# Time mixing: exponents from one difference per pair on VectorE and ReLU on ScalarE, in place of four GpSimd subtractions a batch

**Profiler page.** How to read it: one execution, slowest core, us unless ns; L and a number is a source line. 1 busy time by engine, 2 the same in 40 slices (tenths; PEclk the granted TensorE clock), 3 DMA queues, 4 the chain that set the end, 5 groups by cost and what they waited for, 6 DMA issues and landing times. The chain is left out here.

```text
span 4082.0 us, 82259 instructions
## 1 busy us (share of the span) xinstructions
PE 3280.0 (80%) x26708; PEld 2537.5 (62%) x26708; DVE 2597.8 (64%) x6210; ACT 2176.6 (53%) x6836; POOL 1706.3 (42%) x1427
## 2 busy tenths in 40 slices
PE   3499999999999999999999893888725549559885
PEld 1277777877787778777777671666512226347653
DVE  5378777777787778877877455522129989663220
ACT  2377767776776677767777580222215439303221
POOL 0033333333333333333333220588838855218887
PEclk9699999999999999999999896798867769759887
DMA  1222322222222222222322213133330000302333
GB/s 47 86 69 71 77 73 72 77 70 70 69 69 69 70 69 69 69 70 71 80 75 70 64 37 95 28 40 41 42 61 0 0 6 27 109 11 39 41 41 36
DMA packets 512767, 232.76 MB, mean 57 GB/s; under 512 B 217937, under 2 KB 488145, under 8 KB 512338
## 3 DMA queue, kind: packets, MB, share of 16 engines
q1 hardware_dynamic: 467138, 193.72, 18.5%
q0 software_dynamic: 45056, 33.59, 6.3%
q10 hardware_dynamic: 144, 0.07, 0.0%
HBM read 149.44 MB, written 77.86 MB: 56 GB/s over the span
## 5 line engine op out<-in xcount | busy, mean ns | idle before, releaser
L894 POOL TENSOR_TENSOR gd_delta_d<-gd_delta,gd_end_decay 128x512 f32<-128x512 f32 x128 | 187.3, 1483 | 969.1 <-DVE gd_delta L1011 968.9
L626 PE MATMUL gd_W<-gd_w_all,gd_ht 128*128 128x512 f32 x512 | 273.0, 658 | 39.4 <-POOL gd_ht L882 18.9
L914 POOL TENSOR_TENSOR gd_v_s<-gd_v_s,gd_minus_root_k 128x512 f32<-128x512 f32 x128 | 130.5, 1041 | 343.5 <-DVE gd_minus_root_k L961 343.5
L945 DVE TENSOR_TENSOR_SCAN gd_decay<-gd_alpha,gd_four_ident 128x512 f32<-128x512 f32 x128 | 248.6, 1943 | 4.1 <-PEq L685 4.1
L626 PE MATMUL gd_Y<-gd_w_all,gd_ht 128*128 128x512 f32 x512 | 242.3, 596 | 2.7 <-ACT gd_v_s L777 2.7
L1635 POOL DMA_INDIRECT out_x<-moe2x_made,moe2x_token x128 | 212.0, 1656 | 41.3 <-issue 37.5
L1635 POOL DMA_INDIRECT moe_acc<-moex_made,moex_token x128 | 212.1, 1657 | 40.9 <-issue 38.1
L817 ACT ACTIVATE gd_sq_o<-gd_o 128x128 f32<-128x128 f32 x512 | 152.1, 298 | 115.0 <-DVE gd_o L1028 89.9
L1765 DVE TENSOR_TENSOR moe2x_biased<-moe2x_down,moe_b_all 128x512 f32<-128x512 f32 x32 | 22.1, 692 | 292.3 <-PE moe2x_down L1684 292.3
L1765 DVE TENSOR_TENSOR moex_biased<-moex_down,moe_b_all 128x512 f32<-128x512 f32 x32 | 22.1, 692 | 289.5 <-PE moex_down L1684 289.5
L1624 POOL DMA_INDIRECT m_X<-moe_rows,moe2x_token x128 | 131.9, 1030 | 170.7 <-DVE moe2x_token L1757 132.0
(11 more groups left out here) (452 smaller groups left out, 10019.4 us busy)
## 6 DMA issues: line engine op xcount, KB each, us to landing
gd_alpha<-alpha_dram SPq DMA_DIRECT2D x64, 512.0 KB, 3.8
neg_dram<-gd_neg_lt SPq DMA_DIRECT2D x128, 256.0 KB, 3.1
gd_inv<-inv_dram SPq DMA_DIRECT2D x64, 512.0 KB, 4.3
gd_inv_t<-inv_dram SPq DMA_DIRECT2D x64, 512.0 KB, 5.5
inv_dram<-gd_base_w SPq DMA_DIRECT2D x128, 64.0 KB, 2.6
gd_base_a<-neg_dram SPq DMA_DIRECT2D x64, 64.0 KB, 2.8
moe_rows<-ff_stage_g SPq DMA_DIRECT2D x16, 256.0 KB, 2.3
moe_acc<-m_X SPq DMA_DIRECT2D x1, 4096.0 KB
```

Of the source, the lines that this page charges most:

```text
L626: nc.tensor.matmul(bank[bank_of(name, g)][:, :], ht[:, :], w_all[:, n, g * 512:(g + 1) * 512], start=True, stop=True).then_inc(filled[bank ...
L894: tt(delta_d[g][:, :, :], delta[g][:, :, :], bc(end_decay[c % 2][:, g, :], P), ALU.mult).then_inc(made["delta_decayed"], 1)
L914: tt(v[:, :, :], v[:, :, :], bc(minus_root_k[:, g, :], P), ALU.mult).then_inc(made["v_scaled"], 1)
L945: nc.vector.tensor_tensor_scan(flat(decay[g]), alpha[:, g * 512:(g + 1) * 512], flat(four_ident), 0.0, ALU.mult, ALU.add).then_inc(made["s ...
```

**Timings so far.**

| what | value |
|---|---|
| median of 3 runs | 4063.34 us (4063.21 to 4069.88) |
| the profiled execution's own time | 4083.74 us |
| its span | 4082.0 us |
| busy: PE, DVE, ACT, POOL | 3280.0, 2597.8, 2176.6, 1706.3 us |
| time mixing's y (L1959) | 16 of them, first and last start 3084.9 and 3332.5 us |

**Reference program.**

```python
w = -jnp.exp(time_decay)
u = time_first
def step(carry, kv):
    aa, bb, pp = carry
    kt, vt = kv
    ww = u + kt
    p = jnp.maximum(pp, ww)
    e1 = jnp.exp(pp - p)
    e2 = jnp.exp(ww - p)
    out = (e1 * aa + e2 * vt) / (e1 * bb + e2)
    ww2 = pp + w
    p2 = jnp.maximum(ww2, kt)
    e1b = jnp.exp(ww2 - p2)
    e2b = jnp.exp(kt - p2)
    return ((e1b * aa + e2b * vt, e1b * bb + e2b, p2), out)
```

**Patch.** A pair's two exponents are now both made from one difference, x: ReLU(-x) and ReLU(x), each negated by the scale of the exponential that reads it. VectorE makes the two differences `lead_now` and `lead` (the pass that made `top` is replaced by the first), ScalarE makes four ReLUs (`clip`), and GpSimd's `arguments` is gone. The four exponent tiles have one buffer each, the two differences have two.

```diff
-        a_keep, a_new, p_keep, p_new, top = (pair(n) for n in ("a_keep", "a_new", "p_keep", "p_new", "top"))
+        lead, lead_now = pair("lead"), pair("lead_now")
+        a_keep, a_new, p_keep, p_new = (s.sb(n, [P, S]) for n in ("a_keep", "a_new", "p_keep", "p_new"))
...
             def take_k(b):
                 act.wait_ge(kvr_ready, 3 * b + 1)
                 if b >= 2:
-                    act.wait_ge(a_ready, b - 1)
-                    act.wait_ge(p_ready, b - 1)
+                    act.wait_ge(lead_ready, b - 1)
                 nc.scalar.activation(ks[b % 2][:, :], kvr[0][:, :], ACT.Copy).then_inc(k_ready, 1)
...
+            def clip(b):
+                act.wait_ge(lead_ready, b + 1)
+                if b:
+                    act.wait_ge(f_ready, b)
+                x, now = lead[b % 2][:, :], lead_now[b % 2][:, :]
+                nc.scalar.activation(a_keep[:, :], x, ACT.Relu, scale=-1.0)
+                nc.scalar.activation(a_new[:, :], x, ACT.Relu)
+                nc.scalar.activation(p_keep[:, :], now, ACT.Relu)
+                nc.scalar.activation(p_new[:, :], now, ACT.Relu, scale=-1.0).then_inc(clipped, 1)
+
             def first_exps(b):
                 p = b % 2
-                act.wait_ge(a_ready, b + 1)
+                act.wait_ge(clipped, b + 1)
                 if b >= 2:
                     act.wait_ge(num_ready, b - 1)
-                nc.scalar.activation(e_keep[p][:, :], a_keep[p][:, :], ACT.Exp, bias=V("w"))
-                nc.scalar.activation(e_new[p][:, :], a_new[p][:, :], ACT.Exp).then_inc(e_ready, 1)
+                nc.scalar.activation(e_keep[p][:, :], a_keep[:, :], ACT.Exp, scale=-1.0)
+                nc.scalar.activation(e_new[p][:, :], a_new[:, :], ACT.Exp, scale=-1.0).then_inc(e_ready, 1)
 
             def second_exps(b):
                 p = b % 2
-                act.wait_ge(p_ready, b + 1)
                 if b >= 2:
                     act.wait_ge(fa_part, b - 1)
                     act.wait_ge(fb_ready, b - 1)
-                nc.scalar.activation(f_keep[p][:, :], p_keep[p][:, :], ACT.Exp)
-                nc.scalar.activation(f_new[p][:, :], p_new[p][:, :], ACT.Exp, bias=V("time_first")).then_inc(f_ready, 1)
+                nc.scalar.activation(f_keep[p][:, :], p_keep[:, :], ACT.Exp, scale=-1.0)
+                nc.scalar.activation(f_new[p][:, :], p_new[:, :], ACT.Exp, scale=-1.0).then_inc(f_ready, 1)
...
-                run(n, (scale, 4), (take_k, 2), (keep, 3), (first_exps, 1), (take_v, 2), (take_h, 3), (second_exps, 1), (take_r, 2))
+                run(n, (scale, 4), (take_k, 2), (keep, 3), (clip, 1), (first_exps, 1), (take_v, 2), (take_h, 3), (second_exps, 1), (take_r, 2))
...
-            def arguments(b):
-                p = b % 2
-                pool.wait_ge(peaked, b + 1)
-                if b >= 2:
-                    pool.wait_ge(e_ready, b - 1)
-                tt(a_keep[p][:, :], peak[p][:, 0:S], peak[p][:, 1:], ALU.subtract)
-                tt(a_new[p][:, :], ks[p][:, :], peak[p][:, 1:], ALU.subtract).then_inc(a_ready, 1)
-                pool.wait_ge(top_ready, b + 1)
-                if b >= 2:
-                    pool.wait_ge(f_ready, b - 1)
-                tt(p_keep[p][:, :], peak[p][:, 0:S], top[p][:, :], ALU.subtract)
-                tt(p_new[p][:, :], ks[p][:, :], top[p][:, :], ALU.subtract).then_inc(p_ready, 1)
...
-                run(n, (output, -1), (with_v, 0), (arguments, 1), (part_of_fa, 0))
+                run(n, (output, -1), (with_v, 0), (part_of_fa, 0))
...
                 dve.wait_ge(k_ready, b + 1)
                 if b >= 2:
-                    dve.wait_ge(a_ready, b - 1)
-                    dve.wait_ge(p_ready, b - 1)
+                    dve.wait_ge(lead_ready, b - 1)
+                    dve.wait_ge(clipped, b - 1)
                 nc.vector.tensor_tensor_scan(peak[p][:, 1:], decay_row[:, :], ks[p][:, :], -1e38, ALU.add, ALU.max).then_inc(peaked, 1)
                 dve.wait_ge(peaked, b + 1)
-                stt(top[p][:, :], ks[p][:, :], V("time_first"), peak[p][:, 0:S], ALU.add, ALU.max).then_inc(top_ready, 1)
+                stt(lead_now[p][:, :], ks[p][:, :], V("time_first"), peak[p][:, 0:S], ALU.add, ALU.subtract)
+                stt(lead[p][:, :], peak[p][:, 0:S], V("w"), ks[p][:, :], ALU.add, ALU.subtract).then_inc(lead_ready, 1)
```

More of the change, by code:

```diff
@@ L1822, in rwkv_mix_phase @@
         (loaded, chain, w_ready, decay_exp, set_up, var_ready, root_ready, scaled, staged, kept, turned, h_ready, kvr_ready, k_ready,
-         v_ready, r_ready, peaked, top_ready, a_ready, p_ready, e_ready, f_ready, ev_ready, fv_ready, den_ready, num_ready, fa_part, fb_ready,
+         v_ready, r_ready, peaked, lead_ready, clipped, e_ready, f_ready, ev_ready, fv_ready, den_ready, num_ready, fa_part, fb_ready,
          fa_ready, y_ready, att_ready, added) = (s.sem(n) for n in (
              "loaded", "chain", "w_ready", "decay_exp", "set_up", "var_ready", "root_ready", "scaled", "staged", "kept", "turned",
-             "h_ready", "kvr_ready", "k_ready", "v_ready", "r_ready", "peaked", "top_ready", "a_ready", "p_ready", "e_ready", "f_ready",
+             "h_ready", "kvr_ready", "k_ready", "v_ready", "r_ready", "peaked", "lead_ready", "clipped", "e_ready", "f_ready",
              "ev_ready", "fv_ready", "den_ready", "num_ready", "fa_part", "fb_ready", "fa_ready", "y_ready", "att_ready", "added"))
```

**Estimate beforehand.** VectorE was taken to bound time mixing. Net 1.9 us a step, about 28 us over 15 steps, against about 2.5 us of filling once, gave 25 us off: 4038 us, range 4027 to 4052.

**After the run.** The edit saved 0.65% of the run time.

The changed kernel takes 4041.36 us (median of 6 runs, 4037.56 to 4053.16), beside 4069.98 us (6 runs, 4063.21 to 4081.77) for the kernel before on the same chips. The ratio is 0.9935 with a 95% interval of 0.9915 to 0.9955, so 26.5 us less (18 to 35). The profiled execution took 4040.56 us, its span is 4038.8 us.

The account below looks back on a forecast made before the run.

Parts of the forecast that it names:

- VectorE sets the pace: In steady time mixing VectorE was taken as pacing: busy 49.59 of 50 us, GpSimd 41.97, ScalarE 22.43.
- VectorE's passes are slow where GpSimd works beside them: In time mixing, den scan 2.28 us beside GpSimd against 1.23 before; a denominator pass 1.64 against 0.69.
- Freed: den scan, num scan, two denominator passes, 3.6 us: Saved per step on VectorE: den scan 1.05 us, num scan 0.75, two denominator passes 0.9 each; 3.6 us together.
- Added: one pass beside GpSimd, 1.65 us: Added per time-mixing step on VectorE: one pass running beside GpSimd, 1.65 us by its like.
- the two terms: Per time-mixing step on VectorE: 3.6 us freed and 1.65 us added, net 1.9 us saved.
- ScalarE's four ReLUs only cost at the fill, 2.5 us: Four ReLUs of about 0.63 us per batch on ScalarE, on the path only while the pipeline fills: about 2.5 us once.
- The way to the other side: Four remaining GpSimd passes keep VectorE's passes slow; 15 steps of 1.65 us plus 2.5 us filling give 4090 us; slower 0.04.

**Why the prediction was right.**

The main cause of the gain is that VectorE, which paces time mixing, waits its turn behind a GpSimd pass four times in every step and no longer seven times. The steady step went from 16.88 to 14.88 us, and the stage from 306.4 to 280.9 us, 25.5 us of the measured 26.5 (18 to 35). With GpSimd's four subtractions cut to one column in the kernel before and nothing added on VectorE the step was 14.29 us: the three delays fewer are worth 2.59 us, and the pass that the change adds on VectorE takes 0.59 us of it back. With nothing but four such passes put back on GpSimd in the changed kernel, writing to a tile that nobody reads, it took 4077 us beside about 4076 for the kernel before, and the gain was gone (ratio 1.0003, 0.9989 to 1.0017).

- **VectorE sets the pace, before and after.** Held: 49.59 us busy of 50 before, 49.55 after.
- **VectorE's passes are slow where GpSimd works beside them.** Held, and narrower than it was put. It is the passes with two tensors in SBUF, and of those the ones that find a GpSimd pass running. The first den scan, read as one "before GpSimd is loaded", took its 1.23 us with a GpSimd pass beside it that had started 0.05 us later; this pass waited, not the scan. The two denominator rows that were compared, 1.64 and 0.69 us, are of two different passes; the one that took 0.69 at the end also took 1.64 in the steady step, so the difference stands. The reciprocal took 3.35 us with or without GpSimd, and two GpSimd passes added beside it left the 15 steps at 220.8 us.
- **Freed: den scan, num scan, two denominator passes, 3.6 us.** Held in the changed kernel: 2.28 to 1.21, 1.99 to 1.19, 1.51 to 0.66 and 1.64 to 0.69 us, in sum 3.67. The four GpSimd passes that are left lay where the prediction put them: beside the peak scan, the two differences and one denominator pass.
- **Added: one pass beside GpSimd, 1.65 us.** It took 1.75 us, and from its start to the next one's 1.67. With the freed 3.67 this gives the net 2.0 us of the step; 1.9 was forecast. The forecast took 28 us for 15 steps, they gave 26.9, since the first and last steps are shorter than the steady one (on average 16.51 us before, 14.72 after).
- **But the two terms are no prices of their two causes.** This step of the reasoning missed: it took the slowness to belong to the place of a VectorE pass. With the four GpSimd passes cut to one column and no VectorE pass added (4037 us, ratio 0.991), the step fell by 2.59 us and not by 3.6, because the den scan stayed slow (2.29). With a further VectorE pass added to the changed kernel (4060 us, ratio 0.9948), the step grew by 0.65 us and not by 1.65. The charge goes with the GpSimd pass: each that meets two-input passes delays one of them, and a pass added in front takes the delay over from the one behind. Nor do four GpSimd passes fewer mean four delays fewer: before the change the part of the numerator lay mostly beside the reciprocal and delayed nothing, now it delays a denominator pass. The overstatement of 1.0 us stands in both terms, once as gain and once as cost, and cancels; the sum came out because the prediction had right which passes would be slow, not because it had the price of either cause. Someone who had added up the same rows for the removal alone would have been 19 us off: 15 steps of 3.6 us are 54 us, the stage gave 306.4 - 271.1 = 35.3 (15 us of the miss are the price; the rest, that not every step is a steady one).
- **ScalarE's four ReLUs only cost at the fill, 2.5 us.** Held as to the place; the size was 1.4 us, by which the first finished batch comes later. This miss of 1.1 us and the one of 1.1 us in the 15 steps cancel, which is luck. The den scans' wait for ScalarE went from 0.7 to 2.1 us, and with the ReLU work doubled it went to 4.2 us while the steps stayed as they were. ScalarE is busy 33.02 us of 50 after the change. No table load came with the ReLUs: time mixing has three of 1.28 us each in both traces. The Trainium skill, ScalarE: Activation LUTs, section "Table sets: the hidden batching unit", has ReLU in every table set; the trace agrees with it.
- **The way to the other side**, that the four remaining GpSimd passes stretch so as to meet all of VectorE's, didn't come about. Each delays one VectorE pass, and four of the nine that have two inputs in SBUF are slow. The time would have been 4090 us by this rival; 4041.36 were measured.

The forecast was 4038 us, 25 us below the 4063.34 known then; measured are 4041.36, and 4069.98 for the kernel before. The stage accounts for the 25 us almost to the microsecond (15 steps 26.9 us shorter, the fill 1.4 us longer). The two profiled executions differ by 43.2 us, and 15.0 of it was there before the changed code ran; read from the spans alone, the change would have looked more than half as large again as it is.

**What to carry to other kernels.**

Where VectorE paces a stage with two-input passes in SBUF, count the GpSimd passes that meet them: each costs VectorE some 0.7 to 1.1 us at 128x512 in f32, whichever pass happens to be met. Count them as they will lie after the change: here four passes went and a fifth moved in from beside the reciprocal, so three delays were saved. Moving such work to an engine with room, here ScalarE, pays even if VectorE has to take an extra pass, since an extra pass costs its undisturbed time (0.6 us) so long as the number of meetings stays the same. GpSimd work that can't go is best laid beside a one-input pass such as a reciprocal, or, on the evidence of a single pass here (0.68 us beside y), beside one that reads PSUM.

**What the runs showed of the hardware.**

- VectorE and GpSimd took turns pass by pass: a GpSimd pass of one column took 1.10 us beside a scan and 0.18 us between two passes of VectorE; a full GpSimd subtraction took 1.02 us beside the reciprocal and 1.65 us on average (the four put back) where most of it alternated with two-input passes. The time that a pass stands waiting is in its duration, so it counts as busy in the profile.
- Of two passes that meet, the one that started first kept its undisturbed time: a den scan took 1.23 us with a GpSimd product that began 0.05 us after it, and the product took 2.25 us, where an undelayed GpSimd pass of its size takes 1.26.
- The delay moves, it doesn't multiply: with two, three or four VectorE passes ahead of the den scan, the three GpSimd passes there made three passes slow each time (peak scan, `top` and den scan; peak scan and both differences; peak scan, the extra pass and the first difference).
